# Where the row-maximum units and the turn stand among scores and prob-times-v in a fused cross-attention and mixture kernel

### What is the reference?

```python
def xattn(q, k, v, ...):                  # 16 heads of 16; q 512 rows, k and v 1601 rows per batch entry
    qh, kh, vh = split_heads(q @ wq + bq), split_heads(k @ wk + bk), split_heads(v @ wv + bv)
    attn = softmax(einsum('bhsk,bhtk->bhst', qh, kh) / sqrt(16), axis=-1)
    return merge_heads(einsum('bhst,bhtk->bhsk', attn, vh)) @ wo + bo
x = x + tanh(g_xattn) * xattn(layernorm(x), ctx, ctx, ...)
x = x + tanh(g_ffn) * ffn(layernorm(x))   # 8 dense experts 256 -> 1024 -> 256, gated by an entmax router
```

### Which lines change?

Each pair of `ITEM_PLAN` is (items between scores and prob times v, items after prob times v) of one step. The number of items in each step, and their order among themselves, stay as they are. Two steps, the fourth and the seventh, have two items.

```diff
-        ITEM_PLAN = ((0, 1), (0, 1), (1, 0), (1, 1), (0, 1), (0, 1), (1, 1))
+        ITEM_PLAN = ((1, 0), (1, 0), (1, 0), (2, 0), (1, 0), (1, 0), (2, 0))
```

### Where does the old version spend its time?

One profiled execution on the slowest core, in us unless ns is written; L12 is line 12 of the kernel. 1 busy time (PEld: TensorE's weight loads), 2 busy tenths in 40 slices (PEclk: granted clock), 3 DMA queues, 4 the chain that ended last, 5 costly groups with the idle time before them and its releaser, 6 DMA issues.

```text
span 209.2 us, 4853 instructions; the slowest of 8 cores (208.2 to 209.3 us)
## 1 busy us (share of the span) xinstructions
PE 202.4 (97%) x1869; PEld 161.2 (77%) x1869; DVE 166.0 (79%) x332; ACT 147.0 (70%) x305; POOL 42.5 (20%) x66
## 2 busy tenths in 40 slices
PE   8899998999999999999999999999999999999994
PEld 8897886554455545444468999998999999999993
DVE  2596899789999899984956988886898788978552
ACT  2474425788878888798833988885888888888550
POOL 8126980002021643508002004100000000000000
PEclk9999999999999999999999999999999999999999
DMA  6973376679800002301400055555155555000001
GB/s 134 262 247 117 123 304 267 259 255 273 277 5 3 0 5 81 122 0 38 166 0 3 0 204 205 201 183 179 53 190 208 201 202 201 0 3 0 0 3 50
DMA packets 7079, 26.27 MB, mean 126 GB/s; under 512 B 1384, under 2 KB 3312, under 8 KB 5008
## 3 DMA queue, kind: packets, MB, share of 16 engines
q1 hardware_dynamic: 7056, 25.96, 36.7%
HBM read 19.98 MB, written 0.26 MB: 97 GB/s over the span
## 4 chain that ended last, share of the span: by engine, by line
PE 85%; ACT 5%; DVE 4%; DMA 3%; issue 1%; SPq 1%; DVEq 0%
PE psum L1342 22%; PE psum L1362 22%; PE psum L1248 13%; PE psum L1062 9%; PE psum L1124 8%; PE psum L1235 7%; ACT prob L618 3%; DMA wk_raw<-in_wk 3%; DVE mx L762 1%; PE psum L1139 1%; ACT o_sb L609 1%; PE psum L1192 1%; PE psum L1154 1%; DVE divided L825 1%; PE psum L1392 1%
## 5 line engine op out<-in xcount | busy, mean ns | idle before, releaser
L762 DVE TENSOR_REDUCE mx<-psum 128x2 f32<-128x800 f32 (+2 forms) x64 | 61.4, 989 | 6.8 <-PE psum L1124 6.5
L618 ACT ACTIVATE prob<-psum 128x512 f32<-128x512 f32 (+1 forms) x112 | 57.2, 567 | 13.0 <-PE psum L1235 10.6
L889 DVE TENSOR_TENSOR w_lo<-w_raw,w_hi 128x512 fp32r<-128x512 f32 x56 | 38.4, 686 | 12.1 <-ACT w_hi L603 12.0
L1362 PE MATMUL psum<-w_hi,h_hi 128*128 128x256 f32 x128 | 36.1, 282 | 0.0
L1362 PE MATMUL psum<-w_hi,h_lo 128*128 128x256 f32 x128 | 35.9, 281 | 0.0
L1362 PE MATMUL psum<-w_lo,h_hi 128*128 128x256 f32 x128 | 35.8, 280 | 0.0
L1248 PE MATMUL psum<-prob,v_sb 128*17 128x256 f32 (+1 forms) x416 | 35.1, 385 | 0.5
L603 ACT ACTIVATE w_hi<-w_raw 128x512 fp32r<-128x512 f32 x56 | 35.2, 629 | 0.0
L1342 PE MATMUL psum<-xT_hi,w_hi 128*128 128x256 f32 x128 | 33.2, 281 | 0.1
L660 ACT ACTIVATE r_sb<-psum,cols_c 128x256 f32<-128x256 f32 x64 | 30.2, 473 | 4.2 <-PE psum L1342 2.9
L1342 PE MATMUL psum<-xT_hi,w_lo 128*128 128x256 f32 x128 | 32.9, 280 | 0.0
(11 more groups left out here) (176 smaller groups left out, 276.8 us busy)
## 6 DMA issues: line engine op xcount, KB each, us to landing
w_raw<-in_W SPq DMA_DIRECT2D x16, 1024.0 KB, 5.9
k_st<-kp_hi SPq DMA_DIRECT2D x14, 200.2 KB, 2.3
k_st<-kp_lo SPq DMA_DIRECT2D x7, 200.2 KB, 2.3
ctx_raw<-in_ctxT SPq DMA_DIRECT2D x2, 400.0 KB, 8.5
q_st<-qp_hi SPq DMA_DIRECT2D x4, 128.0 KB, 2.3
ctx_raw<-in_ctxT SPq DMA_DIRECT2D x1, 402.0 KB, 5.7
ctx_raw<-in_ctxT SPq DMA_DIRECT2D x1, 399.0 KB, 10.0
k_st<-kp_hi SPq DMA_DIRECT2D x6, 50.0 KB, 1.9
```

What stands on the lines that cost most here:

```text
L618: eng.activation(prob[gs % PR][0:r, 0:len(tiles), h, :], score_bank(gs, h)[0:r, 0:S * len(tiles)] .rearrange("p (n s) -> p n s", s=S), ACT ...
L762: eng.tensor_reduce(mx2[:, g % 2, st, :, c], slot_of(item).rearrange("p (h t) -> p h t", h=HG)[:, :, 0:real_width(c)], AX.X, ALU.max).then ...
L889: eng.tensor_tensor(dst, raw, hi.bitcast(fp32), ALU.subtract).then_inc(S_("we_lo"), 1)
L1362: last = eng.matmul(expert_out(e, i), (h_hi, h_lo)[a][j % HR][:, 128 * i:128 * i + 128], w2[e % 2][c][:, f, :], start=(f == 0 and (i == 0 ...
```

### How fast was the old version?

| what | value |
|---|---|
| time, median of 3 runs | 211.32 us (211.2 to 212.8) |
| profiled execution: its own time, its span | 211.08 us, 209.3 us |
| busy over the span: PE, DVE, ACT, POOL | 202.4, 166.0, 147.0, 42.5 us |
| chain that ended last: PE, ACT, DVE | 85%, 5%, 4% |
| one maximum unit's reduction on DVE (L762), x64 | 989 ns mean |
| one exponential on ACT (L618), x112 | 567 ns mean |
| start of prob times v of one group's first step to that of the next, in the chain of waits | 64.95 to 73.75 us, 8.80 us |
| granted TensorE clock | 0.998 on the profiled core, 1.000 on the others |

### What was predicted before the run?

The prediction took TensorE to set the pace, with the change saving it nothing; 0.1 us a group in the ScalarE loop plus 0.1 us of slot wait, over six to seven groups, made 211.3 + 1.3 = 212.6 us, within 210.6 to 215.2.

### Did it help?

| | before | after |
|---|---|---|
| time, median of 7 runs | 211.2 us | 213.86 us (213.27 to 214.49) |
| profiled execution: span of its slowest core | 209.3 us | 211.5 us |
| busy over the span: PE, DVE, ACT, POOL | 202.4, 166.0, 147.0, 42.5 us | 205.2, 165.2, 146.9, 42.6 us |
| DVE idle just before the units' reductions (L762) | 6.8 us | 11.2 us |
| first prob times v of one group to that of the next | 8.80 us | 9.13 us |

A forecast was written before the change was run, and what follows sets the result against it.

The forecast's parts named there:

- the loop through ScalarE: Scores directly behind prob times v leave 0.08 us for the signal; 0.02 to 0.03 us lost in five more steps, 0.1 us a group.
- the addition of the turn: Seventh step: the second of two adjacent units waits 0.1 us for this 0.42 us addition, behind a 0.97 us VectorE reduction.
- TensorE sets the pace: Between about 45 and 92 us TensorE is busy 8.92 of 9.00 us; a one-unit step takes 1.18 us in either order.
- latency of slots, not throughput: VectorE has 0.7 us of slack in nine, so the order of units costs latency and not throughput.
- The pair in the fourth step comes out even: Fourth step: its second unit is due as the reduction of the third ends, so no wait was counted.
- 0.2 us a group over six to seven groups, 1.3 us: Total of the ScalarE loop and slot waits over the groups, added to 211.3 us.
- The other side: Short ScalarE and VectorE stalls of 0.1 to 0.2 us a group vanish: 209.8 us; faster by over 1% given 0.08.

### Why was the prediction right in its range and side, and where it missed?

The change put the maximum units and the turn ahead of prob times v and was forecast at 212.6 us, within 210.6 to 215.2; it took 213.86 us against 211.2 us, by the ratio 1.04% more (0.82 to 1.26%), so that it stayed open on which side of the 1% line it lies. The main cause is the pair of PSUM slots. A unit can load its weights only about 1.55 us after the unit two before it loaded its own: 0.50 us until VectorE starts reducing, 0.99 us of reduction, the rest signal. The changed order has three places in a group where TensorE alone would bring the third unit sooner, after 1.35 us at two of them and 1.44 us at one, and its steps grow there by 0.18, 0.07 and 0.12 us: 9.13 us a group in place of 8.80. With every reduction over only half of its columns, 574 ns in place of 989, the changed and the earlier order both took 208.45 us of span, and the changed one 8.80 us a group; so the reductions carry the whole loss.

The forecast added up two waits, 0.1 us a group in the loop through ScalarE and 0.1 us for the addition of the turn. Neither was found in the changed kernel, and the three that were found are in no term of its sum. It had the kind of the cost right, latency of the two slots at a place where units stand side by side, and the side; that its total still came to about half of the measured loss is luck.

- **That TensorE sets the pace and the order saves it nothing**: right. The changed order without the slot waits takes 8.80 us a group, as the kernel before.
- **That the loss would come as latency of slots, not throughput**: right. VectorE did the same work; its idle time before the reductions rose from 6.8 to 11.2 us. The largest piece of it, 0.57 us a group, stands where prob times v now separates the turn from the next unit; after it three units come at once.
- **The loop through ScalarE, 0.02 to 0.03 us in each of five more steps, 0.1 us a group**: wrong, it costs nothing that shows. The form comes up in six more steps, not five (one of them with half scores). With halved reductions every score stands directly behind prob times v and a step of one unit still takes 1.17 to 1.19 us, and a group 8.80 us against 8.78 for the earlier order with the same reductions. The 0.08 us left for the signal, as the prediction laid them out, were enough.
- **The seventh step, where the second of two units would wait 0.1 us for the addition of the turn**: wrong in place. The addition ended at 70.76, before the pair's first load at 70.83. The wait that exists is the next one, 0.18 us for the unit of the first step of the next group, which the prediction did not look at. The forecast wait came up in orders that put the unit of the fifth step back behind prob times v: it cost 0.06 us in the one that spaced all units, and it was longer where the turn went back too.
- **"The pair in the fourth step comes out even"**: this is the step that failed. It costs 0.12 us in its own step and 0.07 us in the next. The reduction of the third step's unit did end, at 67.09, close to when the pair's second matmul would start; but its weights load ahead of the matmul, 0.11 us behind the first unit's with halved reductions, and had to wait until 67.21, 0.29 us behind them. The fifth step's unit, which TensorE alone would bring 1.35 us behind the pair's first, was not looked at.
- **0.2 us a group over six to seven groups, 1.3 us**: undersized. It was 0.33 us a group, 1.64 us over five full groups and about as much as one group's share before them; the number of groups, six to seven, was about right. Another 0.22 us or so were lost at the start, where VectorE has a backlog of reductions and the fourth step, whose second unit now stands ahead of prob times v, took 1.77 us in place of the later 1.48. The prediction had no term for the start.
- **The other side, stalls vanishing for 1.5 us gained**: did not happen. The wait for the copy of the output remained: the prob times v that TensorE makes in the third step starts 0.42 us after its unit begins, where 0.27 us is usual.

Perfetto Trace Analysis of the Trainium skill, section Optimization Strategy, says that the same gap repeated through a stretch can mean too few PSUM buffers for the next tile. By that, three stalls at the same places of every group point at the two slots; the traces agree on the cause, though the stall shows in distances between starts and not as a gap in TensorE's busy time, with 1.55 us from load to load at two places of the changed kernel's group and in two other orders of the items. No run had a third slot: of the kernel's eight PSUM banks the two slots take four, the scores three and the accumulator one; that part is untried.

VectorE: DVE Perf Modes of the Trainium skill, section The perf-mode tier table, has a free-axis reduction in the slowest mode only, whatever its data. The runs here had fp32 data from PSUM only; with them 400 columns fewer took 415 ns off, 1.04 ns a column. An estimate from these two durations: a reduction that saved 0.2 us, some 190 of the 800 columns, would close the widest of the three stalls.

What stays open: the 0.22 us of the start were read from step lengths; they went with the halved reductions (the first full group begins its prob times v at 46.27 us in the changed order and at 46.25 in the earlier one, where it was 47.90 and 47.35), but no run undid them alone. Why the slowest core lost some 0.45 us more than the typical one is open too.

### What carries over to other kernels?

With a two-deep ring between a producer and a consumer, lay out the starts of every third item, not of neighbours: the distance from an item to the second one behind it must exceed hand-over plus consumption, here 1.55 us, and a reorder that keeps the number of items and the busy shares can break it. A long piece of unrelated producer work is useful between items that share the ring, so put it where three would otherwise stand close. Where it stood between an item whose result comes back quickly (the turn) and the next unit, VectorE sat idle for 0.3 to 0.57 us, but that alone cost little: the order that kept this and spaced the units took 8.87 us a group in place of 8.80. Test such a theory by shortening the consumer in both orders; undoing half of the reorder (the two pairs split by prob times v again) made new close triples, and the loss stayed at 2.3 us.

### What did the runs show of the hardware that was not expected?

- A stall of TensorE does not show in its busy time: 8.71 us busy of 8.80 before and 9.04 of 9.13 after. The distances between starts, and the start of the weight load against the end of the reduction, show it.
- A small lateness of the matmul is a larger one of the step. Against halved reductions, the first step's unit began 0.42 us after its scores in place of 0.35, but the next prob times v 0.38 us after the unit in place of 0.27: 0.18 us lost for 0.07 us seen at the matmul, since the waiting weight load lost its overlap with the scores ahead of it.
- Two units side by side are cheap when the slots are free: half scores and two units in the seventh step took 1.18 us with their prob times v, about as long as whole scores and one unit (1.17).
